# A blockwise 4-bit feed-forward layer with fewer passes per value, interleaved jobs and its weights quantised in the stage before

### What does this kernel compute?

```python
BLOCK = 16
_GRID = [0.0, 0.5, 1.0, 1.5, 2.0, 3.0, 4.0, 6.0]
_MID = [0.25, 0.75, 1.25, 1.75, 2.5, 3.5, 5.0]
def fp4_quant_dequant(x):
    xb = x.reshape(shape[:-1] + (shape[-1] // BLOCK, BLOCK))
    scale = jnp.max(jnp.abs(xb), axis=-1, keepdims=True) / 6.0
    scale = jnp.maximum(scale, jnp.float32(1e-12))
    xn = xb / scale
    idx = jnp.searchsorted(_MID, jnp.abs(xn))
    q = _GRID[idx] * jnp.sign(xn) * scale
    return q.reshape(shape)
def fp4_linear(x, w):
    return jnp.einsum('bsk,nk->bsn', fp4_quant_dequant(x), fp4_quant_dequant(w))
...
gate = fp4_linear(x, w_gate)      # 2048 x 352
y = fp4_linear(x, w_up)           # 2048 x 352
h = jax.nn.silu(gate) * y
return fp4_linear(h, w_down)      # 2048 x 128
...
x = L0_attn_X
x = x + _L0_attn_ref(_layernorm(x), ...)   # 16 heads, weights 1 / (eps + distance)^2
x = x + _L0_ffn_ref(_layernorm(x), w_gate, w_up, w_down)
x = x + _L1_attn_ref(_layernorm(x), ...)
x = x + _L1_ffn_ref(_layernorm(x), ...)
```

### Which lines change?

The feed-forward layer takes its norm into its own block. The grid value is made by adding and taking away an offset that is a multiple, 2^22, of the value's magnitude, at least 1.5, rounded to bf16; the sign is kept, so the sign pass and GpSimd's multiplication by it are gone. The jobs are interleaved: VectorE does steps of job n and of job n-1 in turn, TensorE projects a pair ahead of the transposes of another, and the silu values and output sums have two buffers. The three weights are quantised on VectorE in the opening of the distance attention, in slots of its ring of weights that are still free, stored to DRAM and loaded again by the feed-forward stage. The host lays two of the weights out differently. The diff is cut: most removed lines of the feed-forward layer, which stand in the listing above, and declarations are left out.

```diff
-FP4_MIDDLES = (0.25, 0.75, 1.25, 1.75, 2.5, 3.5, 5.0)
+FP4_CLAMP = 1.5
+FP4_OFFSET = float(2 ** 22)
+FP4_DIVISOR = (1.0 + 2.0 ** -23) / 6.0
...
+    FP4_PARTS = 10
+    FP4_SHAPES = ((CHUNK, CHUNKS * E), (CHUNK, CHUNKS * E), (P, INNER))
+    FP4_PLACE, FP4_LEVEL = RING - 4, RING - 1
...
             load_o(p)
+        for n, (parts, width) in enumerate(FP4_SHAPES):
+            sp.dma_start(weights[0:parts, FP4_PLACE + n, 0:width], fp4_in[n]).then_inc(fp4_loaded, 16)
...
         move_q_aux(0)
+        sp.wait_ge(fp4_chain, FP4_PARTS * len(FP4_SHAPES))
+        for n, (parts, width) in enumerate(FP4_SHAPES):
+            sp.dma_start(fp4_out[n], weights[0:parts, FP4_PLACE + n, 0:width]).then_inc(fp4_stored, 16)
         for s in range(STEPS):
...
             dve.wait_ge(scored, g + 1)
+            if g == FP4_PLACE:
+                dve.wait_ge(fp4_stored, 48)
...
+        def quantise(k):
+            n, part = divmod(k, FP4_PARTS)
+            parts, width = FP4_SHAPES[n]
+            nb = width // FP4_BLOCK
+            flat, y = weights[0:parts, FP4_PLACE + n, 0:width], weights[0:parts, FP4_LEVEL, 0:width]
+            shift = fp4_offset[0:parts, 0:width]
+            peak, scale, inverse = (t[0:parts, 0:nb] for t in (fp4_peak, fp4_scale, fp4_inverse))
+            def blocks_of(t):
+                return t.rearrange("p (b c) -> p b c", c=FP4_BLOCK)
+            def spread(t):
+                return t.unsqueeze(2).broadcast_to([parts, nb, FP4_BLOCK])
+            if k == 0:
+                dve.wait_ge(fp4_loaded, 48)
+            else:
+                dve.wait_ge(fp4_chain, k)
+            if part == 0:
+                done = dve.tensor_reduce(peak, blocks_of(flat), AX.X, ALU.max, apply_absolute_value=True)
+            elif part == 1:
+                done = dve.tensor_scalar(scale, peak, 1.0 / 6.0, 1e-12, ALU.mult, ALU.max)
+            elif part == 2:
+                done = dve.tensor_scalar(peak, peak, FP4_DIVISOR, 1e-12, ALU.mult, ALU.max)
+            elif part == 3:
+                done = dve.reciprocal(inverse, peak)
+            elif part == 4:
+                done = dve.tensor_tensor(blocks_of(y), blocks_of(flat), spread(inverse), ALU.mult)
+            elif part == 5:
+                done = dve.scalar_tensor_tensor(shift, y, -1.0, y, ALU.mult, ALU.max)
+            elif part == 6:
+                done = dve.tensor_scalar(shift, shift, FP4_CLAMP, FP4_OFFSET, ALU.max, ALU.mult)
+            elif part == 7:
+                done = dve.tensor_tensor(y, y, shift, ALU.add)
+            elif part == 8:
+                done = dve.tensor_tensor(y, y, shift, ALU.subtract)
+            else:
+                done = dve.tensor_tensor(blocks_of(flat), blocks_of(y), spread(scale), ALU.mult)
+            done.then_inc(fp4_chain, 1)
         dve.wait_ge(primed, 1)
         dve.wait_ge(loaded_t, 16)
+        quantised = 0
         for b in range(BLOCKS):
             keys_high(0, b)
             keys_rest(0, b)
+            for _ in range(5):
+                if quantised < FP4_PARTS * len(FP4_SHAPES):
+                    quantise(quantised)
+                    quantised += 1
             rank_four(("NK", 0, b), add_k, keep_k)
+            for _ in range(3):
+                if quantised < FP4_PARTS * len(FP4_SHAPES):
+                    quantise(quantised)
+                    quantised += 1
             value(0, b)
...
+    WIDEST = 2 * INNER
+    WEIGHT_TURNS = 3
+    JOBS = BLOCKS + PAIRS
+    xn = sb("xn", [P, TILES, E])
+    stats = sb("stats", [P, TILES, 6])
+    moments = sb("moments", [P, TILES, 2])
+    std = sb("std", [P, TILES])
+    rstd = sb("rstd", [P, TILES])
+    eps = sb("eps", [P, 1])
...
+    silu = sb("silu", [P, 2, 2, INNER])
...
+    level = sb("level", [P, 2, WIDEST])
+    offset = sb("offset", [P, 2, WIDEST], BF16)
+    peak = sb("peak", [P, 2, WIDEST // FP4_BLOCK])
+    scale = sb("scale", [P, 2, WIDEST // FP4_BLOCK])
+    divisor = sb("divisor", [P, 2, WIDEST // FP4_BLOCK])
+    inverse = sb("inverse", [P, 2, WIDEST // FP4_BLOCK])
...
+        sp.dma_start(gate_q[:, :, :].rearrange("p a b -> p (a b)"), weights_in[0]).then_inc(loaded, 16)
+        sp.dma_start(up_q[:, :, :].rearrange("p a b -> p (a b)"), weights_in[1]).then_inc(loaded, 16)
+        sp.dma_start(down_q[:, :], weights_in[2]).then_inc(loaded, 16)
...
+        def multiply(i):
+            dve.wait_ge(silu_ready, i + 1)
+            dve.wait_ge(up_ready, i + 1)
+            if i >= 2:
+                dve.wait_ge(peaked, BLOCKS + i - 1)
+                dve.wait_ge(normalised, BLOCKS + i - 1)
+            dve.tensor_tensor(hidden[:, i % 2, :, :], silu[:, i % 2, :, :], upped[:, :, 0:INNER],
+                              ALU.mult).then_inc(hidden_ready, 1)
+        def find_peaks(n):
+            nb = width_of(n) // FP4_BLOCK
+            if n < BLOCKS:
+                dve.wait_ge(have_rows, 4 * n + 4)
+            else:
+                dve.wait_ge(hidden_ready, n - BLOCKS + 1)
+            if n >= 2:
+                dve.wait_ge(floored, 2 * (n - 1))
+            dve.tensor_reduce(peak[:, n % 2, 0:nb], blocks_of(source_of(n)), AX.X, ALU.max,
+                              apply_absolute_value=True).then_inc(peaked, 1)
+        def floor(n):
+            nb = width_of(n) // FP4_BLOCK
+            dve.wait_ge(peaked, n + 1)
             if n >= 2:
                 dve.wait_ge(quantised, n - 1)
...
+                dve.wait_ge(inverted, n - 1)
+            dve.tensor_scalar(divisor[:, n % 2, 0:nb], peak[:, n % 2, 0:nb], FP4_DIVISOR, 1e-12, ALU.mult,
+                              ALU.max).then_inc(floored, 1)
+            dve.tensor_scalar(scale[:, n % 2, 0:nb], peak[:, n % 2, 0:nb], 1.0 / 6.0, 1e-12, ALU.mult,
+                              ALU.max).then_inc(floored, 1)
+        def invert(n):
+            nb = width_of(n) // FP4_BLOCK
+            dve.wait_ge(floored, 2 * (n + 1))
+            if n >= 2:
+                dve.wait_ge(normalised, n - 1)
+            dve.reciprocal(inverse[:, n % 2, 0:nb], divisor[:, n % 2, 0:nb]).then_inc(inverted, 1)
+        def normalise(n):
+            dve.wait_ge(inverted, n + 1)
+            if n >= 2:
+                dve.wait_ge(quantised, n - 1)
+            dve.tensor_tensor(blocks_of(level[:, n % 2, 0:width_of(n)]), blocks_of(source_of(n)), spread(inverse, n),
+                              ALU.mult).then_inc(normalised, 1)
+        def make_offset(n):
             dve.wait_ge(sized, n + 1)
...
+            shift_by = offset[:, n % 2, 0:width_of(n)]
+            dve.tensor_scalar(shift_by, shift_by, FP4_CLAMP, FP4_OFFSET, ALU.max, ALU.mult).then_inc(offset_ready, 1)
...
+        def shift(n):
+            dve.wait_ge(offset_ready, n + 1)
+            y = level[:, n % 2, 0:width_of(n)]
+            dve.tensor_tensor(y, y, offset[:, n % 2, 0:width_of(n)], ALU.add).then_inc(shifted, 1)
+        def shift_back(n):
+            dve.wait_ge(shifted, n + 1)
+            y = level[:, n % 2, 0:width_of(n)]
+            dve.tensor_tensor(y, y, offset[:, n % 2, 0:width_of(n)], ALU.subtract).then_inc(levelled, 1)
+        def add(j):
+            dve.wait_ge(down_ready, j + 1)
+            rows = x[:, 2 * j:2 * j + 2, :]
+            out = downed[:, j % 2, 0:2 * E].rearrange("p (t e) -> p t e", t=2)
+            dve.tensor_tensor(rows, rows, out, ALU.add).then_inc(added, 1)
+        dve.memset(eps[:, :], LN_EPS)
+        for t in range(TILES):
+            dve.bn_stats(stats[:, t, :], x[:, t, :]).then_inc(have_stats, 1)
+        for t in range(TILES):
+            dve.wait_ge(have_stats, t + 1)
+            dve.bn_aggr(moments[:, t, :], stats[:, t, :]).then_inc(have_moments, 1)
+        dve.wait_ge(have_std, 1)
+        dve.reciprocal(rstd[:, :], std[:, :]).then_inc(have_rstd, 1)
+        dve.wait_ge(have_rstd, 1)
+        for t in range(TILES):
+            dve.tensor_scalar(xn[:, t, :], x[:, t, :], moments[:, t, 0:1], rstd[:, t:t + 1],
+                              ALU.subtract, ALU.mult).then_inc(have_rows, 1)
+        for n in range(JOBS + 1):
+            if BLOCKS <= n < JOBS:
+                multiply(n - BLOCKS)
+            if n < JOBS:
+                find_peaks(n)
+            if n >= 1:
+                make_offset(n - 1)
+            if n < JOBS:
+                floor(n)
+            if n >= 1:
+                shift(n - 1)
+            if n < JOBS:
+                invert(n)
+            if n >= 1:
+                shift_back(n - 1)
+            if BLOCKS + 3 <= n < JOBS:
+                add(n - BLOCKS - 3)
+            if n < JOBS:
+                normalise(n)
+        for j in range(PAIRS - 3, PAIRS):
+            add(j)
...
+        for n in range(JOBS):
             pool.wait_ge(levelled, n + 1)
...
+            if n >= BLOCKS + 2:
+                pool.wait_ge(turned_full, WEIGHT_TURNS + n - 1)
+            pool.tensor_tensor(blocks_of(result_of(n)), blocks_of(level[:, n % 2, 0:width_of(n)]), spread(scale, n),
```

(220 more changed lines are left out.)

30 lines of the change are left out of this document (3 added, 27 removed).

### What did one profiled run look like?

One profiled execution on the slowest core, in us unless ns is written; L12 is line 12 of the kernel. 1 busy time (PEld: TensorE's weight loads), 2 busy tenths in 40 slices (PEclk: granted clock), 3 DMA queues, 4 the chain that ended last, 5 costly groups with the idle time before them and its releaser, 6 DMA issues. The chain is left out here.

```text
span 3026.6 us, 29066 instructions
## 1 busy us (share of the span) xinstructions
PE 2553.2 (84%) x10104; PEld 1216.3 (40%) x10104; DVE 1877.7 (62%) x2629; ACT 1907.3 (63%) x1295; POOL 1798.7 (59%) x824
## 2 busy tenths in 40 slices
PE   4889999999999999998962454889989899989997
PEld 2434334343343343433321242445445444444443
DVE  4767767777677776775745873546655555545552
ACT  0799999999999999999991221223333333333333
POOL 0377777777777777777773213245646454545654
PEclk8899999999999999999985566889999999999998
DMA  4112121221212212121100003222121221212200
GB/s 126 43 47 71 39 78 34 48 73 38 75 35 54 67 37 75 34 57 39 22 0 7 0 0 84 68 53 48 43 59 37 55 58 42 49 42 46 50 22 19
DMA packets 86215, 141.94 MB, mean 47 GB/s; under 512 B 15094, under 2 KB 21174, under 8 KB 85942
## 3 DMA queue, kind: packets, MB, share of 16 engines
q1 hardware_dynamic: 86070, 140.09, 19.3%
HBM read 37.14 MB, written 26.74 MB: 21 GB/s over the span
## 5 line engine op out<-in xcount | busy, mean ns | idle before, releaser
L480 POOL TENSOR_TENSOR da_sums<-da_sums,da_weights 128x1024 f32<-128x1024 f32 x448 | 1069.1, 2386 | 171.3 <-ACT da_weights L455 134.4
L558 DVE TENSOR_SCALAR da_weights<-da_scores 128x1024 f32<-128x1024 f32 x512 | 625.0, 1221 | 371.8 <-PE da_scores L401 370.0
L1332 ACT ACTIVATE ca_weights<-ca_scores 128x512 f32<-128x512 f32 (+3 forms) x640 | 310.0, 532 | 682.6 <-PE ca_scores L1287 402.6
L1437 POOL TENSOR_TENSOR ca_sums<-ca_sums,ca_weights 128x1024 f32<-128x1024 f32 (+3 forms) x264 | 520.0, 1970 | 340.8 <-ACT ca_weights L1332 335.6
L416 PE MATMUL da_mixed<-da_weights,da_values 128*64 128x512 f32 x2048 | 593.8, 662 | 143.9 <-ACT da_weights L455 143.9
L400 PE MATMUL da_scores<-da_q_high,da_k_both 128*128 128x512 f32 x1024 | 518.2, 506 | 9.4 <-DMA da_q_low<-da_aux 5.7
L445 ACT ACTIVATE da_weights<-da_weights 128x4096 f32<-128x4096 f32 x128 | 456.4, 3614 | 100.8 <-DVE da_weights L558 100.5
L1487 DVE TENSOR_REDUCE ca_maxima<-ca_found 128x1 f32<-128x512 f32 (+3 forms) x640 | 368.7, 606 | 190.0 <-PE ca_found L1216 123.7
L453 ACT ACTIVATE da_weights<-da_weights,da_eps 128x4096 f32<-128x4096 f32 (+1 forms) x96 | 464.8, 4842 | 0.4
L455 ACT ACTIVATE da_weights<-da_weights 128x4096 f32<-128x4096 f32 (+1 forms) x96 | 456.9, 4760 | 9.1 <-ACT da_weights L453 0.4
L401 PE MATMUL da_scores<-da_q_low,da_k_both 128*128 128x512 f32 x1024 | 417.6, 408 | 0.0
(11 more groups left out here) (167 smaller groups left out, 2612.1 us busy)
## 6 DMA issues: line engine op xcount, KB each, us to landing
k_store<-da_top SPq DMA_DIRECT2D x128, 128.0 KB
da_k_both<-k_store SPq DMA_DIRECT2D x32, 512.0 KB
da_q_high<-da_top SPq DMA_DIRECT2D x128, 128.0 KB
ca_k_both<-ca_top SPq DMA_DIRECT2D x128, 128.0 KB, 2.4
ca_q_high<-ca_top SPq DMA_DIRECT2D x128, 128.0 KB, 2.3
k_store<-da_rest SPq DMA_DIRECT2D x64, 128.0 KB
da_q_low<-da_rest SPq DMA_DIRECT2D x64, 128.0 KB
ca_k_both<-ca_rest SPq DMA_DIRECT2D x64, 128.0 KB, 2.3
```

The costliest lines, as they stand in the source:

```text
L480: pool.tensor_tensor(total, total, weights[:, u % RING, :], ALU.add).then_inc(summed, 1)
L558: dve.tensor_scalar(weights[:, g % RING, :], scores[:, g % 2, :], -2.0, 0.0, ALU.mult, ALU.max).then_inc(clipped, 1)
L1437: pool.tensor_tensor(total, total, new, ALU.add).then_inc(summed, 1)
```

### What were the times without the change?

| | us |
|---|---|
| median of 3 runs (3024.22 to 3028.76) | 3024.84 |
| profiled execution | 3028.45 |
| its span | 3026.6 |
| TensorE (PE) busy, of the span | 2553.2 (84%) |
| ScalarE (ACT) busy | 1907.3 (63%) |
| VectorE (DVE) busy | 1877.7 (62%) |
| GpSimd (POOL) busy | 1798.7 (59%) |

### What happened to the run time?

New time over old: 0.9685, so faster.

| | before | after |
|---|---|---|
| median, us (4 runs each) | 3024.53 | 2930.51 (2924.46 to 2935.35) |
| ratio, with 95% interval | | 0.9685 (0.966 to 0.9711) |
| span of the profiled execution, us | 3026.6 | 2924.1 |
| feed-forward layer with its norm, us | 179.87 | 86.77 |
| from its last add to the end of the span, us | 1223.05 | 1212.20 |

The kernel is faster by 94 us between the medians; the ratio stands for 3.15%. Of the 102.5 us between the two profiled spans, 93.1 lie in the layer and 10.9 behind it, where nothing was changed; 1.5 us are lost ahead of it. The kernel's own executions spread over 10.9 us (2924.46 to 2935.35).

A forecast was written before the change was run, and what follows sets the result against it. VectorE was taken to set the pace in the feed-forward layer, with TensorE also limiting; from 3025 us, 81 us less in the layer and 6 us more in the opening gave 2950 us, range 2934 to 2972 us.

The forecast's parts named there:

- that VectorE's passes in the layer decide: Feed-forward layer: VectorE sets the pace while other engines mostly wait; layer predicted at 99 us, 81 us less.
- norm: Start of the feed-forward layer: the norm was put at 10 us.
- four row jobs: Feed-forward layer after its norm: four jobs of about 4 us each, with VectorE passes of 0.69 us.
- eight hidden jobs: Feed-forward layer, jobs over 704 columns: 8 x 7.6 = 61 us.
- tail to the last add: End of the feed-forward layer, from the last division to the last add: 12 us, as nothing overlaps there.
- 7.6 us a pair: Hidden jobs of the feed-forward layer: time per pair with both VectorE's 7 us and TensorE's 7.7 us as limits.
- 1 us for GpSimd: Hidden jobs: 1 us more allowed per job, as a small scale took 1.02 us while GpSimd was busy.
- TensorE's 7.7 us: Hidden jobs: TensorE's time a pair, from 27.59 us busy in 40 us with about 3.6 pairs, clock 0.74.
- the price in the opening: Opening of the distance attention: early weight quantisation costs 6 us for all four blocks, where VectorE's chain sets first scores.
- the wait for the norm terms: Opening: VectorE's wait of 1.51 us before the norm terms hides part of the five weight pieces put there.
- the three pieces behind: Opening: the three later weight pieces are hidden by waits for stores.

### Why the time fell further than the prediction's range

The prediction was 2950 us, with a range of 2934 to 2972 us; the kernel took 2930.5 us.

**The main cause.** The kernel got 94 us faster (3024.5 to 2930.5 us, ratio 0.9685, 0.966 to 0.9711) because the 4-bit feed-forward layer with its norm shrank from 179.87 to 86.77 us. VectorE had less to do there, and waited less:

| kernel | layer, us | VectorE busy in it | VectorE idle in it |
|---|---|---|---|
| before | 179.87 | 142.09 | 37.78 |
| only the grid arithmetic changed | 135.91 | 88.59 | 47.32 |
| the change with the weights quantised in the layer | 100.18 | 82.72 | 17.46 |
| the change | 86.77 | 68.26 | 18.51 |

With only the comparisons replaced by the offset arithmetic, in the old order, the kernel took 2977.7 us, 43.0 less than the kernel before beside it, and the layer 44.0 us less: 53.5 us of passes went and 9.5 us came back as waits. Everything but the early weights took another 35.7 us off the layer, 29.9 of them waits between the engines. The weights' early quantisation took the last 13.4 us; with the weights quantised in the layer the kernel took 2943.0 us, against 2926.2 of the change beside it. How the 35.7 us divide between the order of the jobs, the dropped sign passes and the norm in the block was not measured; 14.7 of them lie ahead of the first hidden product and 21.0 behind it.

**Right: that VectorE's passes in the layer decide, and the order of size.** The prediction had the layer at 99 us, 81 us less. It summed four parts, and three of them held within 2 us:

| part of the layer | predicted, us | measured, us |
|---|---|---|
| norm | 10 | 9.0 (1625.13 to 1634.16) |
| four row jobs | 16 | 14.5 (to 1648.62), 2.96 us of it waiting for ScalarE |
| eight hidden jobs | 61 | 50.0 (to the end of the last division, 1698.60) |
| tail to the last add | 12 | 13.3 (to 1711.90) |

**Wrong: the size of the hidden jobs, 7.6 us a pair, and TensorE as what limits them.** This term holds nearly the whole miss in the layer: eight pairs were put at 61 us and took 50.0, or 6.25 each in the mean. The prediction summed VectorE's passes to 5.9 us, added 1 us for GpSimd, and raised the 7 us to 7.6 because it took TensorE's work on a pair to be 7.7 us. Only the 1 us for GpSimd came near what was stated.

TensorE's 7.7 us were 27.59 us of its time, at the granted clock of 0.74 that the old kernel showed, divided by 3.6 pairs. That clock did not carry over. After the change TensorE was granted 0.93 over 40.06 us, and 1.00 (2.4 GHz) between 1660 and 1690 us; there its work on a pair takes 5.28 us, under VectorE's 6.25, and from 1685 to 1690 us it was busy only 4.22 of 5.00 us. The clock rose with the share of time that TensorE was busy: 27.59 of 40 us before, 30.11 of 40 us at 0.80 with only the arithmetic changed (1690 to 1730 us), 34.79 of 40.06 us at 0.93 after the change. Which part of the change raised it is shown no further than that. The division by 3.6 was off too: the old kernel's adds start 11.07 to 13.32 us apart, 12.09 in the mean, and the 3.6 pairs came from 11.1 us, the shorter of two gaps that alternate. The stretch holds 3.3 pairs at 8.3 us each; this error alone would have raised the forecast.

VectorE's passes last 5.9 us a pair as summed, without what GpSimd adds, but a pair takes only 5.15 us of its time, because neighbours overlap. After the change the product started at 1673.54 and the peaks at 1674.45 us, and the next step at 1675.25 us, 0.80 us behind peaks that last 0.89. In the old chain, in which each pass waits for the one before, passes of 0.89 us start 0.92 us apart:

```profile
1787.27 0.89 DVE L756 SCALAR_TENSOR_TENSOR ff_level<-ff_size,ff_level 128x704 bf16<-128x704 f32 x1
1788.19 0.89 DVE L757 SCALAR_TENSOR_TENSOR ff_level<-ff_size,ff_level 128x704 bf16<-128x704 f32 x1
```

So the pace had to be taken as the larger of VectorE's 6.25 us and TensorE's 5.28 us, and not the old clock carried over. With the division moved ahead of the add, VectorE's chain also came down to 5.28 us, and TensorE was busy for 5.00 of 5.00 us. That the mean over all eight is 6.25 as well is chance: the second product started 9.00 us behind the first, 4.54 of them a wait for TensorE, the next two came after 4.84 and 4.83 us, and only then was the pace 6.25.

**Right in size, in part by luck: the allowance for GpSimd.** The prediction added 1 us a job because a small VectorE operation had been seen to last 1.02 us beside GpSimd. It came as 1.1 us, but on another operation, the division (1.97 us, against 0.88 us when it starts first), and in five of the eight hidden jobs.

**Wrong: the price in the opening, 6 us.** The 30 early steps delayed VectorE's first pass over scores to 77.12, 77.33 and 77.66 us in three profiles, against 75.93, 76.08 and 76.37 us in three without them: 0.8 to 1.7 us. The layer started at 1624.62 to 1626.20 us with them and at 1621.96 to 1623.68 us without, 2.7 us later in the mean, while profiles of one and the same opening differ by up to 1.7 us there. The steps ran where VectorE had waited for TensorE and for stores: its wait for a store ahead of the third block's keys was 3.19 us before and is gone after. The prediction set only the wait for the norm terms (1.51 us) against the five pieces ahead of them, and let the store waits hide only the three pieces behind; in the trace the store waits took up the delay of the five as well.

**Not foreseen: the time behind the layer.** Of the first comparison 10.9 us came from unchanged code, 1223.05 to 1212.20 us. No run ties it to the change: over six profiles of five kernels this part took 1211.48 to 1212.29 us in three and 1220.23 to 1223.05 us in three, and the kernel with the shortest layer (84.29 us, the division moved ahead of the add) had 1222.51 behind it. The changed kernel by itself took 2924.46 to 2935.35 us in its first four executions. The difference goes with TensorE's granted clock in the stages behind: in the first 300 us, most of them causal attention, 878 matmuls were done at 0.80 to 0.81 in the three longer profiles, 906 to 909 at 0.84 to 0.85 in the three shorter. The Trainium skill, "TensorE: Matmul & The Clock Gate", section "What's actually happening", states that the activity monitor behind the clock runs free and does not reset with a kernel's start, so that the moment of a change varies from run to run. The traces agree in that identical code gets its low clock in other places; they don't show what decides in a given execution.

In sum: of the 19.5 us between forecast and median, 12 are the layer (93 instead of 81 us) and 4 to 5 the early steps (1.5 us ahead of the layer in the profiled pair instead of 6). The 3 us left are less than the 12 us by which the rest swings, and a lower bound of 2934 us left no room for that swing on top of a mis-sized pair.

### What carries over to other kernels?

A granted clock read in a stretch in which TensorE waits need not hold when a change fills the waits: here it went from 0.74 to 0.93. Price the engine at the full clock too, and take the larger of the engines' times per job. Count the pairs in a stretch over several of them: two gaps alternated here, and one alone gave 3.6 pairs for 3.3. Short independent steps put where an engine waits for stores or another engine can cost little: here 15 us of steps cost 0.8 to 1.7 us in the opening. In a long kernel compare single profiles stage by stage first: an unchanged stage moved by 12 us here, with the clock.

### What did the runs show of the hardware?

VectorE's division and GpSimd's multiply, both with two float inputs in SBUF, hold each other up, and which of them pays depends on which starts first. With GpSimd first (1677.73 us) its multiply took 1.38 us and VectorE's division, started at 1677.89, 1.97 us; with the division first (1683.74 us) it took 0.88 us and GpSimd's multiply, started at 1683.90, 1.97 us. The Trainium skill, "GPSIMD Engine Reference", section "1. Specifications", says that GpSimd's SBUF interfaces are shared with VectorE and that instructions with two SBUF inputs contend; the division has two such inputs and the traces agree. The extra 1.1 us did not vanish with the exchange, it moved to the engine that had time.

Other operations fared differently. In the kernel before, beside GpSimd's multiplies, the product (one of its inputs lies in PSUM, the memory that TensorE writes) and the search for peaks (one input) took their usual 0.88 and 0.89 us, but a scale of 44 columns, also with one tensor input, took 1.02 us where the same operation takes 0.19 us without GpSimd:

```profile
1782.17 1.52 POOL L790 TENSOR_TENSOR ff_level<-ff_level,ff_sign 128x704 bf16<-128x704 bf16 x1 [9.97 <-DVE ff_level L761]
1782.34 0.88 DVE L772 TENSOR_TENSOR ff_hidden<-ff_silu,ff_upped 128x704 f32<-128x704 f32 x1
1783.25 0.89 DVE L744 TENSOR_REDUCE ff_scale<-ff_hidden 128x44 f32<-128x704 f32 x1
1783.77 1.38 POOL L792 TENSOR_TENSOR ff_hidden_q<-ff_level,ff_half_scale 128x704 f32<-128x704 bf16 x1
1784.17 1.02 DVE L746 TENSOR_SCALAR ff_scale<-ff_scale 128x44 f32<-128x44 f32 x1
```
